# Slot rows by indirect gather, weighted results added to the residual in DRAM, in a two-layer mixture-of-experts kernel

## What was changed

- `slot_x`, `slot_y`, the scatters and the combines are gone. A slot's token numbers and weights are tabled (`slot_i`, `slot_w`): VectorE marks each token's row (`in_row`) and slot (`in_slot`) as ones, and 32 products on TensorE per layer sum them into a table by row and slot.
- GpSimd gathers each slot's rows from `base_d` two slots ahead (`gather`), ScalarE weights the result when it copies it out of PSUM (`copy_y`), and GpSimd adds it to the residual in DRAM by an accumulating indirect transfer (`add_rows`), each after the one before has landed. The residual of layer 0 is `x1_d`, that of layer 1 is `out`. Empty places of a slot point at 128 spare rows.
- The residual with the shared result is stored tile by tile (`store_acc`); layer 1 loads its x from `x1_d`.
- Loads of expert weights move from GpSimd's queue to SyncE's. The first expert's are asked for in the shared stage's last batch, the second's before the slots.
- The routing arithmetic is spread over seven units of the last batch instead of two.
- The loops over batches and GpSimd's loop over slots are written out. The filling of `slot_x` with x (12 transfers of 1 MB) is gone.

```diff
+            def store_acc(l, t):
+                sp.wait_ge(y_added, NT * l + t + 2)
+                sp.dma_start(acc_d[l][t * P:(t + 1) * P, :], xacc[:, t, :]).then_inc(acc_out, 16)
...
+                for t in range(4, NT):
+                    load_x(l, t)
                 if l == 0:
...
+                    sp.wait_ge(consts, 1)
+                    for d in (base_d, *acc_d):
+                        sp.dma_start(d[N:N + P, :], zrow[:, :]).then_inc(spare_zero, 16)
+                store_base(l, 0, 4)
                 for b in range(B):
...
+                    for k in range(8):
+                        for kind, j, q in parts(b, k):
+                            if kind == "fin":
+                                store_base(l, b * 4 + j, q)
+                        if k % 2:
+                            store_acc(l, b * 4 + k // 2)
+                        if b == B - 1 and k == 5:
+                            sp.wait_ge(routed, l + 1)
+                            first = sp.value_load(chosen[0:1, 0:1], min_val=0, max_val=E - 1)
+                            for p in range(NP):
+                                sp.wait_ge(dw_lo, W[l] + NP + p + 1)
+                                load_w(l, first, p, dw_in)
+                second = sp.value_load(chosen[0:1, 1:2], min_val=0, max_val=E - 1)
                 for p in range(NP):
...
+                    sp.wait_ge(dw_lo, W[l] + 2 * NP + p + 1)
+                    load_w(l, second, p, ex_in[l])
+                load_ahead(l, 0, UP_PIECES)
+                with sp.Fori(0, NS - 1) as s:
+                    load_ahead(l, s, DOWN_PIECES)
+                    load_ahead(l, s + 1, UP_PIECES)
+                load_ahead(l, NS - 1, DOWN_PIECES)
+            sp.wait_ge(y_out, 16 * (SLOTS[0] + SLOTS[1]))
+            sp.wait_ge(acc_out, 16 * NT * LAYERS)
+            sp.wait_ge(spare_zero, 48)
...
+            def gather(l, s):
+                if s < 2:
+                    pool.wait_ge(slots_known, l + 1)
+                    pool.wait_ge(xT_ps, X[l] + 2 * NT)
+                    for par in range(2):
+                        pool.wait_ge(base_out[par], 16 * (NT // 2) * (l + 1))
+                else:
+                    pool.wait_ge(xT_ps, X[l] + 2 * NT + s - 1)
+                if l == 0 and s == 0:
+                    pool.wait_ge(spare_zero, 48)
+                nc.gpsimd.indirect_dma_start(xs[s % 2], None, base_d[:, :],
+                                             bass.IndirectOffsetOnAxis(ap=slot_i[:, s:s + 1], axis=0)).then_inc(xs_in[s % 2], 16)
+            def add_rows(l, s):
+                pool.wait_ge(y_copied, l * SLOTS[0] + s + 1)
+                if s == 0:
+                    pool.wait_ge(acc_out, 16 * NT * (l + 1))
+                if l or s:
+                    pool.wait_ge(y_out, 16 * (l * SLOTS[0] + s))
+                nc.gpsimd.indirect_dma_start(acc_d[l][:, :], bass.IndirectOffsetOnAxis(ap=slot_i[:, s:s + 1], axis=0),
+                                             yb[s % 2][:, :], None, compute_op=ALU.add).then_inc(y_out, 16)
...
+                for s in range(2):
+                    gather(l, s)
+                for s in range(NS):
+                    if s:
+                        add_rows(l, s - 1)
+                    if s + 2 < NS:
+                        gather(l, s + 2)
+                    n = NW // 2 + (s - 2) // 2
+                    if l == 0 and 2 <= s < 2 + NW:
+                        if s % 2 == 0:
+                            products(n, n % 2, load=n + 2 < NW)
+                            add_den(n, n % 2)
+                        else:
+                            add_num(n)
+                            if n + 1 < NW:
+                                clamp(n + 1, (n + 1) % 2)
+                add_rows(l, NS - 1)
+            o = pool.value_load(tab[0:1, ORD, NS - 1:NS], min_val=0, max_val=EM - 1)
+            for p in range(NP):
+                pool.wait_ge(ex_in[LAYERS - 1][p], o * 16 + 32)
+                pool.sem_inc(raw_landed, 1)
...
             def copy_y(l, s, par, first=False):
                 act.wait_ge(unit_done, U[l] + 2 * NT + s + 1)
                 if first:
-                    act.wait_ge(base_out[par], 16 * (NT // 2) * (l + 1) + 16)
-                else:
-                    act.wait_ge(y_out[par], 16 * (l * SLOTS[0] // 2) + 8 * (s - par))
-                nc.scalar.activation(yb[par][:, :], Y[:, :], ACT.Copy).then_inc(y_copied, 1)
+                    act.wait_ge(base_out[par], 16 * (NT // 2) * (l + 1))
+                    act.wait_ge(slots_known, l + 1)
+                else:
+                    act.wait_ge(y_out, 16 * l * SLOTS[0] + 16 * (s - 1))
+                nc.scalar.activation(yb[par][:, :], Y[:, :], ACT.Copy, scale=slot_w[:, ds(s, 1)]).then_inc(y_copied, 1)
...
+                link(nc.vector.tensor_copy(pos_i[:, :], pos2[:, :]))
+                link(nc.vector.tensor_scalar(pos_i[:, :], pos_i[:, :], 7, None, ALU.logical_shift_right))
+                link(nc.vector.tensor_copy(slot_s[:, :], pos_i[:, :]))
+                link(nc.vector.scalar_tensor_tensor(row_q[:, :], slot_s[:, :], -float(P), pos2[:, :], ALU.mult, ALU.add))
+            def each(a, n):
+                return a[:, :].rearrange("p (k a) -> p k a", a=1).to_broadcast([P, K * NT, n])
+            def mark_rows(l):
+                link(nc.vector.tensor_tensor(in_row, iota_q[:, :].rearrange("p (a q) -> p a q", a=1).to_broadcast([P, K * NT, P]),
+                                             each(row_q, P), ALU.is_equal))
+            def mark_slots(l):
+                NS = SLOTS[l]
+                by_token, by_weight = in_slot(l)[:, :, 0, :], in_slot(l)[:, :, 1, :]
+                link(nc.vector.scalar_tensor_tensor(by_token, iota_s[:, 0:NS].rearrange("p (a s) -> p a s", a=1).to_broadcast([P, K * NT, NS]),
+                                                    -1.0, each(slot_s, NS), ALU.add, ALU.is_equal))
+                link(nc.vector.tensor_tensor(by_weight, by_token, each(wsel2, NS), ALU.mult))
+                nc.vector.tensor_tensor(by_token, by_token, each(token1[:, :, :].rearrange("p k t -> p (k t)"), NS),
+                                        ALU.mult).then_inc(rt_dve, 1)
+            def know_slots(l):
+                NS = SLOTS[l]
+                dve.wait_ge(rt_pe, 2 * l + 2)
+                spare, token = slot_f[:, 0, 0:NS], slot_f[:, 1, 0:NS]
+                nc.vector.tensor_copy(slot_w[:, 0:NS], LG[:, NS:2 * NS])
+                nc.vector.tensor_scalar(spare, LG[:, 0:NS], 0.0, None, ALU.is_equal)
+                link(nc.vector.tensor_scalar(token, LG[:, 0:NS], -1.0, None, ALU.add))
+                link(nc.vector.scalar_tensor_tensor(token, spare, spare1[:, :], token, ALU.mult, ALU.add))
+                nc.vector.tensor_copy(slot_i[:, 0:NS], token).then_inc(slots_known, 1)
...
                         if last and k == 0:
-                            route_choose(l)
-                        if last and k == 1:
-                            route_place(l)
-                per = 8 + (4 * WKV_LINKS if l == 0 else 4)
-                with dve.Fori(0, B - 1) as b:
-                    enter(b, per)
+                            route_scores(l)
+                        if last and k in (0, 1):
+                            route_choose(l, k)
+                        if last and k == 2:
+                            place_tables(l)
+                        if last and k == 3:
+                            place_tokens(l)
+                        if last and k == 4:
+                            mark_rows(l)
+                        if last and k == 5:
+                            mark_slots(l)
+                        if last and k == 6:
+                            know_slots(l)
+                for b in range(B):
                     batch(b)
...
+                        if last and k == 7:
+                            pe.wait_ge(rt_dve, 3 if l == 0 else 8)
+                            NS = SLOTS[l]
+                            for i in range(K * NT):
+                                done = nc.tensor.matmul(LG[:, 0:2 * NS], in_row[:, i, :], in_slot(l)[:, i, :, :].rearrange("p a s -> p (a s)"),
+                                                        start=(i == 0), stop=(i == K * NT - 1))
+                            done.then_inc(rt_pe, 1)
```

More of the change, by code:

```diff
@@ L118, in build @@
         seg = sb("seg", [P, EM, NT])
-        rA, rB, rC, rD = xin[0], fwd, rec, bTs
+        rA, rB, rC, rD = sb("rA", [P, D]), fwd, rec, bTs
+        zrow = rA
         oh = [ekv, eukv]
@@ L123, in build, with in_slot @@
         cnt = [sb(f"cnt{i}", [P, EM]) for i in range(4)]
-        wsel = [sb(f"wsel{i}", [P, NT]) for i in range(2)]
-        pos = [sb(f"pos{i}", [P, NT], i32) for i in range(2)]
+        wsel2 = sb("wsel2", [P, K * NT])
+        wsel = [wsel2[:, j * NT:(j + 1) * NT] for j in range(K)]
+        pos2 = sb("pos2", [P, K * NT])
+        pos_i = sb("pos_i", [P, K * NT], i32)
```

(185 more changed lines are left out.)

221 lines of the change are left out of this document (75 added, 146 removed).

## The computation

```python
# base = sigmoid(r) * num / den * (0.8 + 0.2 * tf), r = x: forward and backward scans over T = 512
x = x + L0_ffn(L0_cond(x, side, side, w, u, cond))
x = x + L1_ffn(L1_cond(x, side, side, w, u, cond))

def L0_ffn(x):                                    # L1_ffn: other scores, same shape of work
    scores = sigmoid(x @ gate_w.T)
    idx = top_k(scores + router_bias, 2)
    w = scores[idx] / sum(scores[idx])
    routed = sum over e of gate_full[:, e] * ((silu(x @ W1[e]) * (x @ W3[e])) @ W2[e])
    shared = (silu(x @ sw1.T) * (x @ sw3.T)) @ sw2.T
    return routed + shared
```

## The kernel as it stood

| | us |
|---|---|
| time before, median of 3 runs | 1534.48 (1529.93 to 1536.63) |
| span of the profiled execution | 1529.8 |
| TensorE busy (PE) | 1103.3 (72%) |
| VectorE busy (DVE) | 1000.7 (65%) |
| ScalarE busy (ACT) | 446.9 (29%) |
| GpSimd busy (POOL) | 505.5 (33%) |
| DMA queue software_dynamic (issued by GpSimd) | 103.56 MB, 20.5% of 16 engines |
| DMA queue hardware_dynamic (issued by SyncE) | 88.21 MB, 16.8% of 16 engines |

### Profiler output for the unedited kernel

The page is one execution under the profiler, slowest core; times in us unless marked ns, Lnnn a source line. Parts: engine busy times, 40 slices in busy tenths (PEclk is TensorE's granted clock), DMA queues, the critical chain, the costliest instruction groups (busy, mean ns, idle before and its releaser), DMA issues.

```text
span 1529.8 us, 22736 instructions
## 1 busy us (share of the span) xinstructions
PE 1103.3 (72%) x5901; PEld 1000.7 (65%) x5902; DVE 1000.7 (65%) x1243; ACT 446.9 (29%) x734; POOL 505.5 (33%) x443
## 2 busy tenths in 40 slices
PE   0088778787578688867772899996849899998620
PEld 0077767677467667756651899995748788987510
DVE  8979797975349999989884444446425644345635
ACT  3122222211132322232323322221224543344520
POOL 6735453532615455545434111000710100000125
PEclk9998898888888898878795899997969899999955
DMA  5312221216652321242326121103655644236748
GB/s 181 138 63 96 89 89 69 96 69 217 241 177 75 113 74 67 67 141 90 106 69 228 57 60 57 34 19 131 249 179 180 214 143 142 75 97 202 238 138 257
DMA packets 66801, 192.33 MB, mean 126 GB/s; under 512 B 9088, under 2 KB 9088, under 8 KB 66560
## 3 DMA queue, kind: packets, MB, share of 16 engines
q0 software_dynamic: 22688, 103.56, 20.5%
q1 hardware_dynamic: 44064, 88.21, 16.8%
HBM read 139.84 MB, written 64.49 MB: 134 GB/s over the span
## 4 chain that ended last, share of the span: by engine, by line
PE 37%; DVE 32%; issue 13%; POOL 6%; DVEq 5%; DMA 4%; ACT 2%; ACTq 0%; POOLq 0%; PEldq 0%; SPq 0%
DVE bwd L734 8%; PE h L1122 8%; PE h L1123 7%; PE h L1124 7%; DVE rec L746 6%; POOL slot_x L401 4%; PE Y L1142 3%; PE Y L1139 3%; PE Y L1138 3%; DVE fwd L733 3%; DVE g L804 2%; DVE rec L744 2%; PE XT L1153 2%; PE GT L1130 2%; PE LG L1110 1%
## 5 line engine op out<-in xcount | busy, mean ns | idle before, releaser
L1122 PE MATMUL h<-w_hi,xTh 128*128 128x352 f32 x1112 | 406.5, 366 | 72.8 <-DVE xTl L775 33.3
L1123 PE MATMUL h<-w_lo,xTh 128*128 128x352 f32 x1112 | 391.3, 352 | 0.0
L1124 PE MATMUL h<-w_hi,xTl 128*128 128x352 f32 x1112 | 388.8, 350 | 0.0
L1122 PEld LDWEIGHTS h<-w_hi,xTh 128*128 128x128 f32 x1112 | 238.4, 214 | 85.5 <-issue 78.5
L1123 PEld LDWEIGHTS h<-w_lo,xTh 128*128 128x128 f32 x1112 | 238.4, 214 | 0.0
L1124 PEld LDWEIGHTS h<-w_hi,xTl 128*128 128x128 f32 x1112 | 236.6, 213 | 0.0
L779 DVE TENSOR_TENSOR gTl<-GT,gTh 128x384 fp32r<-128x384 f32 x150 | 83.5, 556 | 138.7 <-ACT gTh L527 133.0
L1138 PE MATMUL Y<-w_hi,gTh 128*128 128x512 f32 x417 | 171.3, 411 | 1.3 <-ACT gTh L527 1.3
L1139 PE MATMUL Y<-w_lo,gTh 128*128 128x512 f32 x417 | 165.4, 397 | 0.0
L335 POOL DMA_DIRECT2D raw<-in_wts x66 | 35.4, 537 | 383.9 <-DVE w_lo L798 381.3
L1130 PE MATMUL GT<-ident,g 128*128 128x128 f32 x450 | 85.5, 304 | 99.1 <-DVE g L806 99.0
(11 more groups left out here) (162 smaller groups left out, 1678.4 us busy)
## 6 DMA issues: line engine op xcount, KB each, us to landing
raw<-in_wts POOLq DMA_DIRECT2D x44, 704.0 KB, 5.6
bTs<-slot_x SPq DMA_DIRECT2D x86, 256.0 KB, 2.7
slot_y<-yb SPq DMA_DIRECT2D x86, 256.0 KB, 2.0
raw<-in_wts POOLq DMA_DIRECT2D x22, 768.0 KB, 6.3
raw<-in_wts SPq DMA_DIRECT2D x12, 704.0 KB, 6.1
kb<-in_kt POOLq DMA_DIRECT2D x32, 256.0 KB, 3.1
base_d<-yb SPq DMA_DIRECT2D x32, 256.0 KB, 2.0
ratio<-base_d SPq DMA_DIRECT2D x8, 1024.0 KB, 8.9
```

The costliest lines, as they stand in the source:

```text
L1122: nc.tensor.matmul(ps_[par][:, 0:F], hi, w_hi[:, at:at + F], start=(c == 0), stop=False)
L1123: nc.tensor.matmul(ps_[par][:, 0:F], hi, w_lo[:, at:at + F], start=False, stop=False)
L1124: last = nc.tensor.matmul(ps_[par][:, 0:F], lo, w_hi[:, at:at + F], start=False, stop=(c == C - 1))
```

## Measured

The edit cost 12.6% of the run time.

The changed kernel takes 1724.59 us (median of 4 runs, 1714.07 to 1734.5) against 1533.99 us before (median of 4 runs); the ratio is 1.1257 (95% interval 1.1222 to 1.1293). It was forecast at 1461 us with 0.88 for faster, and it is 12.6% slower.

A forecast was written before the change was run, and what follows sets the result against it. It took VectorE to bound layer 0's slots, TensorE layer 1's, and neither the gaps between stages, where the change mostly acts. Terms sum to minus 73 us, giving 1461 us, 8 times in 10 between 1415 and 1512 us.

The forecast's parts named there:

- The step that failed: Slots: each add waits for the one before; 5.6 us fit in 9.3 us (layer 0) and 7.2 us (layer 1); GpSimd has room.
- The full slots: Slots with rows, both layers: no term in the sum, since the chained adds were taken to fit in a slot's time.
- The rival that the prediction named: Slots: accumulate lands in 8.5 us, slot lasts 10 us; 28 us more in layer 0, 129 in layer 1; 1618 us; slower overall 0.10.
- The stretches ahead of the slots: Both layers, before the first slot: terms for scatter, table products, weights, marks and loop turns, in all -15 us.
- the scatter and its wait: At both scatters: TensorE's 38.3 us wait for the first slot shrinks to 4 us each; minus 30 us.
- the table's products: Building the slot table: 64 small TensorE products at 293 ns, the time of a transpose; plus 19 us.
- earlier weights: Ahead of the slots: the next expert weights are asked for earlier; minus 8 us.
- the marks: VectorE's marks of row and slot: 19 us in both layers, half of it hidden; plus 10 us.
- loop turns: Shared stages: fewer loop turns; minus 6 us.
- The end: Last 57 us: 32 gathers, 32 products and 16 stores give way to one last accumulating transfer; 9 us left, minus 48.
- the empty slots: Slots without rows at each layer's end: they may wait for chained adds; plus 5 us over both layers.
- The layer boundary: Between layers: 20.8 us of waits for xin become one accumulate and one load, copies of x go; minus 15 us.

## Looking back

### Why the prediction was wrong

**The main cause.** The change was slower (1724.59 against 1533.99 us) because GpSimd's slot loop issued the gather of slot s+2 behind the add of slot s-1's result. With these two issues exchanged and nothing else, the kernel takes 1475.45 us: 249 us less than as it was made, and 3.8% less than before (ratio 0.9622, interval 0.9588 to 0.9657). With them exchanged in layer 1 alone it takes 1556.99 us, and only layer 1's slots are short again. The wrong order closes a ring (gather lands, transposes, down product of an earlier slot, copy, issue of the add, issue of the next gather) of 12.1 us. Before, the full slots of layer 1 (those with rows in them) followed each other in 7.7 us on average. TensorE's wait for a slot's rows is 125.0 us in layer 1's full slots as the change was made, and 1.4 us with the two issues exchanged.

**The step that failed.** The prediction said of the slots: "one add waits for the one before; 5.6 us fit in the 9.3 us of a slot in layer 0 and the 7.2 us in layer 1, and GpSimd has room". That is a count of throughput, and it holds: GpSimd was busy for 105.91 of the 500.3 us of layer 1's full slots. (The 9.3 and 7.2 us divide stretches of 372 and 333 us by all slots; those with rows in them took 10.7 and 8.2 us, so there was more room still.) But it asked only whether one add fits behind the other, and not that each add also waits for its own slot's result, nor what stands behind it in the queue. The kernel had the answer: in the diff `add_rows(l, s - 1)` above `gather(l, s + 2)`, with a wait for the result of s-1 in the first, and in TensorE's program, which the change leaves alone, `transpose_slot(l, s + 2)` above `down` of slot s. The full slots were forecast at no change and took 252.2 us more.

**The rival that the prediction named was the wrong one.** Its strongest way to slower was an accumulate that lands in 8.5 us, and 1618 us in all. It landed in 4.9 us (median), near the 4.6 us assumed. Written plainly, without the add, and with the order mended, the results cost only some 12 us less (1463.16 us, one run). In the wrong order a plain write saves 118 us (1606.72 us, one run), since the ring goes through the add's issue and through what it does to the next gather and to TensorE's clock. The Trainium skill (DMA: Bandwidth & Descriptors, section "SWDGE vs HWDGE vs iDMA") has accumulating transfers issued from GpSimd only; no run here shows an accumulate from another engine. This kernel issues its gathers from GpSimd too, so both stand in one queue, and in the runs their order is worth 249 us.

**The terms that were right or mis-sized**, by the stretches of the kernel with the order mended against those before:

- The stretches ahead of the slots: forecast -30 us for the scatter and its wait, +19 for the table's products, -8 for earlier weights, +10 for the marks and -6 for loop turns, in all -15 us; measured -20.8 in layer 0 and -16.4 in layer 1, together -37.2 us. The products took 7.3 us a layer, not 9.5, and TensorE waited 1.4 us for the first slot and 4.2 us before the second, where it had waited 19.2 us. The products account for some 4 us of the difference; the rest isn't split.
- The end: forecast 57 to 9 us, minus 48, and some 3 us for the empty slots. Behind the last copy 15.1 us are left, 54.9 before: two adds stand there and not one, because each is issued only when the one before has landed. And ahead of it stand six empty slots (slots without rows), and there the adds are the limit: 5.3 to 5.5 us each. From the last full slot to the end it is 45.4 us against 80.7 us: -35.3 us.
- The layer boundary: forecast -15 us and some 2 for the empty slots. From the last full slot to the first tile of layer 1 it is 38.9 us against 32.6 us: +6.3 us, the wrong way. TensorE's waits for the x of layer 1, which were to go for the most part, are 19.1 us against 20.8 us: that load stands behind the last of the chained adds.
- The full slots: +3.4 us in layer 0 and +7.0 us in layer 1, forecast 0.

Together that is -55.8 us in the profiles, where -73 us was forecast. So all terms but the one of the order came to within 18 us of the forecast in sum; single terms were off by up to 22 us in both directions.

What the empty slots cost is read from the chain of waits of the mended kernel at the end of layer 0 (start, length, piece): one add every 5.4 to 6.1 us, and layer 1's first load behind the last.

```profile
800.50 5.26 DMA x_d<-yb,slot_i
...
806.49 4.65 DMA x_d<-yb,slot_i
...
811.88 5.48 DMA x_d<-yb,slot_i
...
817.44 2.71 DMA xacc<-x_d
...
820.28 1.10 PE XT L1071 x4
```

### What to carry to other kernels

When work moves into an engine's queue, write down for each issue what it waits for and what stands behind it, and follow one item round all engines: a transfer asked for "two ahead" is ahead only if nothing in front of it waits for a newer result. Free share on an engine doesn't say that its queue is free when it is needed. In a loop over tiles put the prefetch above the step that waits for a result, and sum the ring of waits beside the busy times.

### What the runs showed of the hardware

- Median issue and landing of the indirect write of 128 rows of 2 KB from SBUF to DRAM: accumulating, 1.58 us (layer 1; 1.86 us in layer 0) and 4.9 us; plain, 0.98 us (1.14 us in layer 0) and 2.8 us. The indirect gathers of the same size land in 4.2 us (median) with accumulates ahead of them in the queue, in 3.4 us with plain writes; with the gather ahead of the add, in 4.1 and 3.5 us.
- A wait of TensorE cost more than its length: with 2.6 to 3.0 us of idle time in front of the transposes in two rounds of some 12 us, the pieces right behind the wait ran at a granted clock of 0.50 and the later ones at 1.00 of full speed (the two levels, 1.2 and 2.4 GHz), 0.80 on average from 1300 to 1400 us. A product piece of 512 columns took 0.43 us at the lower level and 0.23 us at the upper.
- The lower level fell on the pieces that set the pace. In layer 1's full slots TensorE was busy for 188.5 us with the transposes and the down products as the change was made, and for 120.4 us with the gather ahead of the add; the up and gate products, which stand later in each round, took 170.5 and 180.1 us. So, as an estimate from these busy times, about 68 of the 166.8 us between the two kernels (500.3 against 333.5 us) are the price of the lower clock, and the rest is waiting. The clock was not changed by itself in any run.
